# A two-layer graph network on one core: matmuls in column tiles of 32, and a contraction over 256 columns

## The edit

Every matmul of 128 output rows (products, first-layer matmuls, transpose, projections, bias term) is written as four matmuls on column tiles of 32. The transpose becomes a plain matmul with the identity. The contraction takes two units at a time: a window of 32 columns of `z` that holds the weights of two neighbouring units, moving data of 256 columns (both units), so that row r of PSUM gets in its first 128 columns the even unit's sum and in the other 128 the odd one's. Each is right only in rows of its own parity; VectorE picks by a parity mask in two instructions (which give the row sum too) instead of one reduction. `z` is half as large. TensorE's loop over the 64 graphs is written out; the other engines keep theirs.

```diff
-    ZP = ZW - 1
+    ZP = ZW - 2
...
+        b2two = sb("b2two", [N, 2, HID])
+        parity = sb("parity", [N, 2])
+        acc = sb("acc", [N, 2, HID])
...
-        z = sb("z", [N, ZP + ZW * N])
+        z = sb("z", [N, ZP + ZW * (N // 2)])
...
+        picking = sem("picking")
...
-                z_v = z[:, ZW * half * HALFN:ZW * (half + 1) * HALFN].rearrange("p (u r) -> p u r", r=ZW)[:, :, ZP:ZW]
-                gp.tensor_tensor(z_v, nw[:, 3, :].unsqueeze(2), nw[:, 2, :].unsqueeze(2), ALU.mult).then_inc(w_ready, 1)
+                z_v = z[:, ZW * half * HALFN // 2:ZW * (half + 1) * HALFN // 2].rearrange("p (u r) -> p u r", r=ZW)[:, :, ZP:ZW]
+                gp.tensor_tensor(z_v, nw[:, 3, :].rearrange("p (u r) -> p u r", r=2), nw[:, 2, :].rearrange("p (u r) -> p u r", r=2), ALU.mult).then_inc(w_ready, 1)
...
             def weights_by_node(s, half):
...
-            def sum_row(s):
+            def pick_even(s):
...
-                ve.reduce_sum(accsum[:, 0:1], contr[:, 0:HID], mybir.AxisListType.X).then_inc(acc_sum, 1)
+                ve.tensor_scalar(acc[:, 0, :], contr[:, 0:HID], parity[:, 0:1], None, ALU.mult).then_inc(picking, 1)
+
+            def pick_odd(s):
+                ve.wait_ge(picking, s)
+                ve.scalar_tensor_tensor(acc[:, 1, :], contr[:, HID:2 * HID], parity[:, 1:2], acc[:, 0, :], ALU.mult, ALU.add,
+                                        accum_out=accsum[:, 0:1]).then_inc(acc_sum, 1)
...
             def level(s):
...
             def scale_gamma(s):
...
-                ve.scalar_tensor_tensor(ep[:, 1, :], contr[:, 0:HID], accsum[:, 1:2], gammar[:, :], ALU.add, ALU.mult).then_inc(ep_gamma, 1)
+                ve.scalar_tensor_tensor(ep[:, 1, :], acc[:, 1, :], accsum[:, 1:2], gammar[:, :], ALU.add, ALU.mult).then_inc(ep_gamma, 1)
...
             def end_stats(s):
...
                     for part in range(4):
                         if p > 0 or not first:
...
-                        if p == 11 and part == 1 and not first:
-                            sum_row(s - 1)
+                        if p == 11 and part == 0 and not first:
+                            pick_even(s - 1)
+                        if p == 11 and part == 2 and not first:
+                            pick_odd(s - 1)
                 if last:
...
+            ve.tensor_tensor(parity[:, :], diag4[:, 0:2], diag4[:, 2:4], ALU.add).then_inc(b2s, 1)
+            for e in range(2):
+                ve.tensor_scalar(b2two[:, e, :], b2raw[:, :], sums[:, 1:2], None, ALU.add).then_inc(b2s, 1)
...
             for p in range(LEAD):
...
-            z_v = z[:, ZW * HALFN:2 * ZW * HALFN].rearrange("p (u r) -> p u r", r=ZW)[:, :, ZP:ZW]
-            ve.tensor_tensor(z_v, nw[:, 3, :].unsqueeze(2), nw[:, 2, :].unsqueeze(2), ALU.mult).then_inc(w_ready, 1)
+            z_v = z[:, ZW * HALFN // 2:ZW * HALFN].rearrange("p (u r) -> p u r", r=ZW)[:, :, ZP:ZW]
+            ve.tensor_tensor(z_v, nw[:, 3, :].rearrange("p (u r) -> p u r", r=2), nw[:, 2, :].rearrange("p (u r) -> p u r", r=2), ALU.mult).then_inc(w_ready, 1)
...
-            sum_row(BATCH)
+            pick_even(BATCH)
+            pick_odd(BATCH)
...
         def _(pe):
+
+            def tiled(to, stationary, moving, start, stop):
+                for c in range(0, 128, 32):
+                    last = pe.matmul(to[c:c + 32, :], stationary[:, c:c + 32], moving, start=start, stop=stop)
+                return last
+
             def warm(count, turn):
...
                 for n in range(count):
...
                 for half in range(2):
                     for e in range(UNITS):
-                        last = pe.matmul(ring[:, 2 * TURN[p] + half, HID * e:HID * (e + 1)], h[:, p % HRING, half * UNITS + e, :], w2m[:, :],
-                                         start=True, stop=True)
+                        for c in range(0, 128, 32):
+                            last = pe.matmul(ring[c:c + 32, 2 * TURN[p] + half, HID * e:HID * (e + 1)], h[:, p % HRING, half * UNITS + e, c:c + 32], w2m[:, :],
+                                             start=True, stop=True)
                 last.then_inc(a_made, 1)
...
             def contract_half(s, half):
                 if half == 0:
...
-                    after_earlier(pe, ep_gamma, s - 1)
+                    after_earlier(pe, acc_sum, s - 1)
                 pe.wait_ge(w_ready, half_no(s, half))
                 pe.wait_ge(a_moved, (s - 1) * PAIRS + (half + 1) * HALFP)
                 for step in range(half * HSTEPS, (half + 1) * HSTEPS):
-                    for e in range(UNITS):
+                    for b in range(2):
                         for q in range(COLG):
...
-                            at = ZP + ZW * (UNITS * g + e) - (UNITS * step + e)
-                            last = pe.matmul(contr[32 * q:32 * q + 32, 0:HID], z[:, at:at + ZW],
-                                             a[:, g, :].rearrange("p (b w e) -> p b e w", b=2, e=2)[:, e // 2, e % 2, :],
-                                             start=(step == 0 and e == 0), stop=False)
+                            at = ZP + ZW * (2 * g + b) - (UNITS * step + 2 * b)
+                            last = pe.matmul(contr[32 * q:32 * q + 32, 0:2 * HID].rearrange("p (e w) -> p e w", e=2), z[:, at:at + ZW],
+                                             a[:, g, :].rearrange("p (b w e) -> p b e w", b=2, e=2)[:, b, :, :],
+                                             start=(step == 0 and b == 0), stop=False)
                 last.then_inc(contracted, 1)
...
             def add_b2(s):
...
                 pe.wait_ge(wn_ready, half_no(s, 1))
-                pe.wait_ge(b2s, 2)
-                pe.matmul(contr[:, 0:HID], wn[:, :, :, :].rearrange("p q c e -> p (q c e)"), b2c[:, :], start=False, stop=True).then_inc(summed, 1)
+                pe.wait_ge(b2s, 8)
+                for q in range(COLG):
+                    last = pe.matmul(contr[32 * q:32 * q + 32, 0:2 * HID], wn[:, q, :, :].rearrange("p c e -> p (c e)"), b2two[:, :, :].rearrange("p e w -> p (e w)"),
+                                     start=False, stop=True)
+                last.then_inc(summed, 1)
...
             def support(s):
                 pe.wait_ge(xs_ready, s)
...
-                pe.matmul(misc[:, 0, :], xs[:, :], ahat_t[:, :], start=True, stop=True).then_inc(supp_made, 1)
+                tiled(misc[:, 0, :], xs[:, :], ahat_t[:, :], True, True).then_inc(supp_made, 1)
...
             def linear(s):
                 pe.wait_ge(supp_moved, s)
-                pe.matmul(misc[:, 1, :], supp_t[:, :], w0t[:, :], start=True, stop=True).then_inc(lin_made, 1)
+                tiled(misc[:, 1, :], supp_t[:, :], w0t[:, :], True, True).then_inc(lin_made, 1)
...
             def transpose_x1(s):
                 pe.wait_ge(x1_ready, s)
-                pe.transpose(misc[:, 2, :], x1s[:, :], ident[:, :]).then_inc(x1t_made, 1)
+                tiled(misc[:, 2, :], x1s[:, :], ident[:, :], True, True).then_inc(x1t_made, 1)
...
             def project(s):
                 pe.wait_ge(x1t_moved, s)
-                pe.matmul(misc[:, 3, :], w1a[:, :], x1t[:, :], start=True, stop=True)
-                pe.matmul(misc[:, 0, :], w1b[:, :], x1t[:, :], start=True, stop=True).then_inc(uv_made, 1)
+                tiled(misc[:, 3, :], w1a[:, :], x1t[:, :], True, True)
+                tiled(misc[:, 0, :], w1b[:, :], x1t[:, :], True, True).then_inc(uv_made, 1)
...
             def iteration(s, first, last):
...
             pe.wait_ge(w2s, 6)
-            iteration(1, True, False)
-            with pe.Fori(2, BATCH) as s:
-                iteration(s, False, False)
-            iteration(BATCH, False, True)
+            for s in range(1, BATCH + 1):
+                iteration(s, s == 1, s == BATCH)
             pe.wait_ge(a_moved, BATCH * PAIRS - 3)
...
```

## The program it belongs to

```python
# x, adj: (64, 128, 128)
A_hat = A + eye(N); d = (sum(A_hat, -1) + 1e-6) ** -0.5
out0 = relu(einsum('bnm,bmf->bnf', d[:, :, None] * A_hat * d[:, None, :], x) @ W.T + b)
x = layernorm(x + out0)
hi = x @ W1[:H]; hj = x @ W1[H:]
h = relu(hi[:, :, None, :] + hj[:, None, :, :] + b1)       # (b, i, j, 128)
y = einsum('bijk,kl->bijl', h, W2) + b2
y = layernorm(y) * gamma + beta
x = layernorm(x + einsum('bij,bijh->bih', adj, y))
```

## The kernel as it stood

| | |
|---|---|
| time, median of 3 runs | 2463.39 us (2462.91 to 2463.7) |
| profiled execution | 2464.31 us, span 2462.4 us |
| PE busy | 2441.2 us (99%), x33530 |
| PEld busy | 2396.3 us (97%), x33530 |
| DVE busy | 2382.0 us (97%) |
| ACT busy | 2324.6 us (94%) |
| POOL busy | 786.0 us (32%) |
| granted clock of TensorE | 0.999 |
| DMA | 17.66 MB moved, of it 20 instruction packets (0.27 MB) |

### One profiled run, no edit

The page is one execution under the profiler, slowest core; times in us unless marked ns, Lnnn a source line. Parts: engine busy times, 40 slices in busy tenths (PEclk is TensorE's granted clock), DMA queues, the critical chain, the costliest instruction groups (busy, mean ns, idle before and its releaser), DMA issues.

```text
span 2462.4 us, 93388 instructions
## 1 busy us (share of the span) xinstructions
PE 2441.2 (99%) x33530; PEld 2396.3 (97%) x33530; DVE 2382.0 (97%) x8920; ACT 2324.6 (94%) x5761; POOL 786.0 (32%) x2046
## 2 busy tenths in 40 slices
PE   7999999999999999999999999999999999999998
PEld 7999999999999999999999999999999999999998
DVE  7999999999999999999999999999999999999997
ACT  7999999999999999999999999999999999999996
POOL 2233333332333333333333233333332333333322
PEclk9999999999999999999999999999999999999999
DMA  1000000000000000000000000000000000000000
GB/s 24 5 9 4 9 9 4 9 6 6 9 4 9 9 4 9 5 7 9 4 9 9 4 9 5 7 9 4 9 9 4 9 4 9 9 4 9 8 1 5
DMA packets 38468, 17.66 MB, mean 7 GB/s; under 512 B 4528, under 2 KB 38448, under 8 KB 38448
## 3 DMA queue, kind: packets, MB, share of 16 engines
q1 hardware_dynamic: 37584, 17.06, 2.5%
q10 hardware_dynamic: 864, 0.33, 0.1%
HBM read 13.18 MB, written 4.19 MB: 7 GB/s over the span
## 4 chain that ended last, share of the span: by engine, by line
PE 98%; ACT 1%; DVE 1%; DMA 0%; issue 0%; ACTq 0%; POOL 0%; POOLq 0%; DVEq 0%
PE ring L703 74%; PE contr L719 20%; PE contr L728 1%; PE misc L748 1%; PE misc L740 1%; PE misc L736 1%; PE misc L749 1%; ACT h L587 0%; ACT a L596 0%; PE misc L744 0%; DVE b2len L524 0%; DMA b1c<-in_b 0%; ACTq L667 0%; DVE st L404 0%; DVE h L396 0%
## 5 line engine op out<-in xcount | busy, mean ns | idle before, releaser
L703 PE MATMUL ring<-w2m,h 128*128 128x128 f32 x16384 | 1896.5, 276 | 3.2 <-DVE h L396 3.2
L703 PEld LDWEIGHTS ring<-w2m,h 128*128 128x128 f32 x16384 | 1861.2, 192 | 16.7 <-issue 13.1
L404 DVE BATCH_NORM_STATS2 st<-a 128x6 f32<-128x256 f32 x4096 | 1436.3, 410 | 61.3 <-ACT a L596 51.7
L587 ACT ACTIVATE h<-uv 128x128 f32<-128x128 f32 x4096 | 1309.0, 406 | 0.1
L596 ACT ACTIVATE a<-ring 128x1024 f32<-128x1024 f32 x1024 | 1136.6, 1110 | 111.8 <-PE ring L703 111.8
L396 DVE TENSOR_SCALAR h<-uv 128x128 f32<-128x128 f32 x4096 | 967.6, 292 | 0.0
L719 PE MATMUL contr<-a,z 128*32 128x128 f32 x16384 | 500.3, 277 | 1.3 <-DVE z L566 1.3
L719 PEld LDWEIGHTS contr<-a,z 128*32 128x32 f32 x16384 | 464.0, 108 | 17.2 <-DVE z L566 1.5
L289 POOL TENSOR_TENSOR nw<-y,var 128x64 f32<-128x64 f32 x127 | 45.7, 360 | 781.8 <-ACT y L622 781.8
L278 POOL TENSOR_SCALAR sq<-st,b2len,sums 128x64 f32<-128x64 f32 x127 | 91.9, 724 | 242.3 <-DVE st L404 242.3
L330 POOL TENSOR_SCALAR eprs<-epmv 128x1 f32<-128x1 f32 x64 | 18.9, 295 | 291.7 <-DVE epmv L450 291.7
(11 more groups left out here) (75 smaller groups left out, 865.2 us busy)
## 6 DMA issues: line engine op xcount, KB each, us to landing
adjn<-in_adj SPq DMA_DIRECT2D x64, 64.0 KB, 1.8
nodes<-in_x SPq DMA_DIRECT2D x64, 64.0 KB, 1.9
adjt<-in_adj_t SPq DMA_DIRECT2D x64, 64.0 KB, 1.9
out<-adjn SPq DMA_DIRECT2D x64, 64.0 KB, 1.6
ident<-in_ident ACTq DMA_DIRECT2D x1, 64.0 KB, 2.3
w0t<-in_w_t ACTq DMA_DIRECT2D x1, 64.0 KB, 2.5
b0r<-in_b ACTq DMA_DIRECT2D x1, 64.0 KB, 3.2
w2raw<-in_w SPq DMA_DIRECT2D x1, 64.0 KB, 3.0
```

Source lines behind the costliest of these rows:

```text
L404: last = ve.bn_stats(st[:, n0:n0 + 2, :].rearrange("p e c -> p (e c)"), a[:, g, 2 * b * HID:2 * b * HID + 2 * HID])
L587: last = ac.activation(h[:, p % HRING, half * UNITS + e, :], uv[:, late, 1, :], ACT.Relu, bias=uv[:, late, 0, i:i + 1])
L703: last = pe.matmul(ring[:, 2 * TURN[p] + half, HID * e:HID * (e + 1)], h[:, p % HRING, half * UNITS + e, :], w2m[:, :], start=True, stop=True)
```

## Timing with the edit

The kernel now needs 0.63% less time.

| | before | changed |
|---|---|---|
| median | 2463.15 us (2462.66 to 2463.7, 4 runs) | 2447.16 us (2445.42 to 2452.79, 4 runs) |
| ratio | | 0.9937, 95% interval 0.9926 to 0.9949 |

The changed kernel is 0.6% faster, where 2.3% slower had been forecast. First the page of the changed kernel: busy time by engine, the instruction queue, the chain, and the groups that answer to the earlier trace rows (L725 is the products, L741 the contraction, L611 ScalarE's copy of the ring).

The account below looks back on a forecast made before the run. TensorE was taken to set the time; products +70 to +102 us, contraction -39, program +10 and small matmuls a few us summed to +40 to +85 us, giving 2520 us, 8 in 10 between 2425 and 2590.

Parts of the forecast that it names:

- the price of a tile: Products in column tiles: loading and issuing set the pace, 120 to 122 ns a quad, 70 to 102 us more.
- The duration of one load: TensorE weight loads: 32 columns last 108 ns, 128 last 192, so four small loads are no cheaper than a large one.
- The contraction over 256 columns: Contraction: 2048 quads of 256 columns instead of 4096, at an estimated 225 ns a quad, 461 us, 39 less.
- Changes of width: Bias pass behind the contraction: 0.33 us for two passes against 0.23; what a change of width may cost vanishes.
- The length of the program: TensorE's program: some four times as many instructions, fetched once and never repeated; 10 us allowed.
- The other side of the prediction: Tiles overlap, products keep 112 ns or less, VectorE becomes the limit: about 2425 us; faster given 0.27.

## Review

### Why the prediction was wrong, and what the change did

The prediction was 2520 us (2425 to 2590), slower, on the ground that a tile costs the time to load and issue it, however few columns it streams. The kernel went from 2463.15 to 2447.16 us, ratio 0.9937 (0.9926 to 0.9949).

**The main cause.** TensorE set the time before, and its own work became 45 us shorter: with half of VectorE's and ScalarE's h work left out, so that TensorE alone sets the time, the kernel before took 2456.73 us and the changed one 2411.53. From start to start, 23 us of it lie in the contraction's own columns (462.2 to 439.5 us), 14 in the bias term and the ways in and out of both, where the width no longer changes (72.5 to 58.3), and 7 in products and small matmuls (1886.6 to 1879.5). In the real kernel VectorE (2387.2 us busy, 98% of the span) and ScalarE (2384.6, 97%) keep back 36 us of it: there the contraction and its surroundings still give 23 us (533.9 to 511.1), but products and small matmuls lose 8 to waits (1894.4 to 1902.3).

**The step that failed: the price of a tile.** The prediction read 3.85 us for 128 contraction passes as 120 ns for four tiles, and set the products to 120 to 122 ns, 70 to 102 us more. That stretch, from the first tile's start to the next full-width pass, held a change of width, 205 ns from start to start where a full-width pass takes 112; inside the contraction four tiles came every 114.4 ns. (The 122 ns, busy time over count, hold the changes too.) And the products in tiles were quicker still: 256 in 6.99 us, 109.2 ns for four. From product start to product start they cost 1787.9 us against 1795.3, so the term is 7 us down instead of 70 to 102 up. The duration of one load (108 ns for 32 columns, 192 for 128) was no argument: it is a latency, and loads overlap: the changed kernel's 65536 loads of 110 ns are busy for 1811.9 us together, 27.6 ns each. The Trainium skill, "TensorE: Matmul & The Clock Gate", in the part on the mechanism of packing, has tiles start some 4 ns apart and run side by side; here the starts of four tiles mostly lie a few ns apart (median 7 ns), followed by a longer gap, so the trace agrees with the overlap.

**The contraction over 256 columns: -39 us forecast.** Its own columns fell from 461.3 to 439.0 us, 22 less. The new price was nearly right, 225 ns forecast for four tiles of 256 columns and 220 measured; the old one was again the figure that holds changes of width, 122 ns for four tiles of 128 columns where 114.4 is the pace. And it can't be had alone: with the products and small matmuls of the changed kernel put back at full width it took 2469.3 us, slower than before by 0.27% (0.16 to 0.39), because the way out to full width rose to 308 and 317 ns (behind the bias term and the contraction) and took back all that the columns gave there (461.3 to 440.3 us).

**Changes of width.** The prediction named them in half a sentence, with 0.33 us for the bias term's two passes against 0.23, and gave them no term in its sum. They are what ties the parts together. With tiled products and the other matmuls as before the kernel took 2508.49 us, because its small matmuls took 63 us more, some 100 ns at each entry, second pass and exit (211, 213 and 218 ns against 112). The Trainium skill, "TensorEngine Tiling (Array Packing)", under its key properties, says that changing the tiling mode drains TensorE; the trace agrees, with 205 ns where 112 is the pace.

**The length of the program: +10 us allowed.** The prediction had four times as many instructions for TensorE; it is 76858 passes against 33530, 2.3 times. The 10 us themselves were no large error for the program as written out: in front of the products there are 2.7 us of idle time at issue on the matmuls and 14.4 us on the weight loads. But the count of instructions decides about the parts. All matmuls in tiles and the contraction left at 128 columns took 2538.55 us, as TensorE stopped again and again, in 212 of 344 stops at a distance of 126 to 128 matmuls, which is one 16 KB packet of instructions. The same kernel with 128 matmuls fewer a graph and the same columns (some products left out and replaced by their neighbours') took 2434.43, which is 13 us less than the changed kernel, with a contraction over 128 columns. So the 256 columns matter less for the 22 us than because they bring the program from 669 to 605 packets. And writing it out is needed: with the loop kept the changed kernel took 2870.47 us, 423 us more than without it. At the end of each of the loop's 62 rounds TensorE stopped for 4.3 us (median), 265 us in all from start to start, and behind the stops the granted clock was 0.5 (1.2 GHz) for 348 us in all, where tiles started every 56.6 ns instead of 27.4, another 141 us. The Trainium skill, "Runtime: NRT & Kernel Launch", in the section on instruction fetch mechanics, has instructions fetched in 16 KiB blocks of 256 and a stall at a taken branch whose target lies outside the two fetched blocks. The trace agrees with the blocks, and with the stall for this loop of 155 KB (9.91 MB over 64 graphs). It does not agree with the size of two blocks: the kernel before jumps back over some 67 KB (an estimate, 33530 passes over 64 graphs at the 128 B a pass that 16 KB for 128 give) with 111 to 112 ns from product to product, and the measurement decides. That section of the Trainium skill also has the fetch hidden since the engine handles instructions more slowly than they come; at 27.4 ns for a load and a matmul the stops at the distance of a packet speak against that here, and the measurement decides.

**The other side of the prediction** was that products keep 112 ns or less and VectorE becomes the limit, at 2425 us. That is what came, with too low a price. It left out that TensorE's own pace was 2411 us, close to the limit of the others, so that small waits of three engines add up; and that ScalarE's copy of the products from PSUM would grow from 1110 to 1192 ns, 84 us more busy time. It took 1110 to 1117 ns in all three kernels with full-width products and 1153 to 1192 ns in all six with tiled ones.

**What stays open.** Why the copy is slower was not tried. Nor was writing out the kernel before and nothing else, so the 7 us by which the kernel with only a 256-column contraction is slower than before, most of them between products, aren't divided. That the stops of the kernel with 669 packets are waits for instructions rests on their distance and on the gain with fewer instructions; an experiment that changes the fetch and not the count was not made. The two relieved kernels were timed once each, and their difference of 45 us has no interval.

### What to carry to other kernels

Take a price from between two starts in the middle of a stretch: one read over a whole stretch holds its way out, here 120 ns instead of 114. Before a part of a change is judged, ask which states it makes the engine switch between: 256 columns alone (with the program written out) cost 0.3%, tiled products alone 1.8%, tiles everywhere without the 256 columns 2.9%, and all together gain 0.6%. Count instructions where an engine takes one in some 14 ns, and relieve the other engines in an experiment to read what is left to gain.

### What the runs showed of the hardware

- TensorE very likely ran out of instructions with every matmul in tiles and the contraction at 128 columns. There, with 669 packets of 16 KB, 212 of the 344 intervals over 260 ns lay 126 to 128 matmuls apart, with 27.4 ns a matmul when running; with 605 packets and as many columns 104 us of the time went away.
- A jump back in a loop of 155 KB (9.91 MB / 64 graphs) stops TensorE for some 4.3 us, and the granted clock falls to 0.5 for a while behind the stop (0.94 over the run). Before, with a quarter as many product instructions in the loop, there is no stop: 111 to 112 ns from the last product to the next across the jump.
- Full-width passes between tiles cost 205 to 218 ns at entry, second pass and exit instead of 112, and 308 to 317 ns behind tiles of 256 columns.
- ScalarE's copy of 128 x 1024 from PSUM takes longer while TensorE writes products in tiles: in the changed kernel 1032 ns (median) from its start to the next of ScalarE, against 962 while TensorE contracts; before, 986 and 970.
